# First attention of a fused two-layer decoder block rebuilt on keys-by-queries scores, with token rows and a slot table in place of filled slots

## The edit

The first attention is written anew, in the manner of layer 1's. All sixteen contexts are transposed ahead of the rounds. Scores are formed with keys on the partitions and queries in the columns, four heads at a time in four row groups of TensorE, one PSUM bank each. One VectorE instruction takes maxima over blocks of 32 keys; they are transposed, reduced once more and negated, laid out as rows by four small DMAs, and added to the scores by a matmul of one row against ones. One exponential handles all sixteen heads. Sums are matmuls with ones in four column groups, outputs are formed transposed in four column groups, and both are combined by a reciprocal of 128x512 and a product. The probabilities and the outputs are no longer transposed. The rounds are written out without a loop, in a pipeline of seven steps.

The normalised rows go once to DRAM in token order by a plain DMA; the indirect DMAs write only entries of eight bytes (token, weight) to a table that is cleared at the start. The tables of tiles are computed in the attention's block; the clearing of the partly filled slots is gone. The expert stage, also written out, loads each tile's entries with a DMA, and gathers the token rows with an indirect DMA from GpSimd. TensorE's work on a tile stays as it was.

```diff
-    slots_in = nc.dram_tensor("slots_in", [ZERO_ROW + P, SLOT_W], F32, kind="Internal").ap()
+    rows_in = nc.dram_tensor("rows_in", [B * P, H], F32, kind="Internal").ap()
+    table = nc.dram_tensor("table", [TABLE, 2], F32, kind="Internal").ap()
...
-    NB = B + 4
+    ROUNDS = B + 7
...
+            def lows(b):
+                sp.wait_ge(low_done, b + 1)
+                need(sp, less_done, b)
+                for g in range(HG):
+                    sp.dma_start(lowrow[HD0 * g:HD0 * g + 1, :].rearrange("o (n q) -> o n q", q=HD0),
+                                 low[16 * g:16 * g + 16, :]).then_inc(low_in, 16)
...
+                for c in range(2):
+                    pool.indirect_dma_start(out=table, out_offset=bass.IndirectOffsetOnAxis(
+                        ap=slot[:, p, c:c + 1], axis=0), in_=entry[:, p, c, :], in_offset=None).then_inc(sent[p], 16)
...
+            def scores(b):
+                p = b % 2
+                pe.wait_ge(qT_in, b + 1)
+                pe.wait_ge(kT_in, b + 1)
+                free(pe, "S", "S", b)
+                for g in range(HG):
+                    pe.matmul(S[:, g * 512:(g + 1) * 512], identb[:], mask4[:].rearrange("p a b -> p (a b)"),
+                              start=True, stop=False)
+                for c in range(HC):
+                    for g in range(HG):
+                        r = HD0 * g
+                        last = pe.matmul(S[:, g * 512 + c * P:g * 512 + (c + 1) * P], kT[r:r + HD0, p, c, :],
+                                         qT[r:r + HD0, p, c, :], start=False, stop=c == HC - 1, tile_position=(r, 0))
                 last.then_inc(s_done, 1)
-            def probs_t(b, p, g):
...
+            def less(b):
+                pe.wait_ge(low_in, 64 * (b + 1))
+                for g in range(HG):
+                    r = HD0 * g
+                    last = pe.matmul(S[:, g * 512:(g + 1) * 512], ones[r:r + 1, :], lowrow[r:r + 1, :],
+                                     start=False, stop=True, skip_group_check=True, tile_position=(r, 0))
+                last.then_inc(less_done, 1)
+            def sums(b):
...
+                    last = pe.matmul(N[r:r + HD0, :], ones[:, 0:HD0], PT[:, g, :], start=True, stop=True,
+                                     tile_position=(0, r))
+            def outputs(b):
...
+                for c in range(HC):
+                    for g in range(HG):
+                        r = HD0 * g
+                        last = pe.matmul(O[r:r + HD0, c * P:(c + 1) * P], V[:, b % 2, HG * c + g, :],
+                                         PT[:, g, c * P:(c + 1) * P], start=True, stop=True, tile_position=(0, r))
...
+            for i in range(ROUNDS):
+                go(project, i - 5)
+                go(turn_w, i - 6, 1)
+                go(scores, i - 3)
+                go(turn_w, i - 6, 2)
+                go(rank, i - 6)
+                go(outputs, i - 4)
+                go(turn_w, i - 6, 0)
+                go(x_turn, i - 2)
+                go(values, i - 2)
+                go(maxima_t, i - 3)
+                go(sums, i - 4)
+                go(x2_turn, i - 5)
+                go(queries, i - 2)
+                go(route, i - 5)
+                go(keys, i - 2)
+                go(less, i - 3)
...
+            def maxima(b):
+                dve.wait_ge(s_done, b + 1)
+                need(dve, max_t, b)
+                dve.tensor_reduce(part.rearrange("p (g n) -> p g n", g=HG),
+                                  S[:].rearrange("p (g n q) -> p g n q", g=HG, q=HD0), AX.X, ALU.max,
+                                  apply_transpose=True).then_inc(max_done, 1)
+            def inverses(b):
+                dve.wait_ge(sum_done, b + 1)
+                need(dve, OT_in, b)
+                dve.reciprocal(inv[:], N[:]).then_inc(inv_done, 1)
...
+            for i in range(ROUNDS):
+                run(normed_2, i - 5)
+                run(lowest, i - 3)
+                run(inverses, i - 4)
+                run(normed_1, i - 1)
+                run(outputs_in, i - 4)
+                run(abs_sum, i - 2)
+                run(places, i - 6)
+                run(stats_1, i)
+                run(first_pick, i - 5)
+                run(second_pick, i - 5)
+                run(residual, i - 4)
+                run(stats_2, i - 4)
+                run(maxima, i - 2)
...
@@ experts @@
-            for e in range(E):
-                pool.indirect_dma_start(out=slots_in, out_offset=bass.IndirectOffsetOnAxis(
-                    ap=idx[:, e:e + 1], axis=0), in_=zeros[:], in_offset=None).then_inc(padded, 16)
-            pool.wait_ge(padded, 16 * E)
+            for b in range(SLOT_TILES):
+                pool.wait_ge(ld_ids[b % 4], 16 * (b // 4 + 1))
+                need(pool, x_t, b - 1)
+                pool.indirect_dma_start(out=xg[:, b % 2, :], out_offset=None, in_=rows_in,
+                                        in_offset=bass.IndirectOffsetOnAxis(ap=ids[:, b, 0:1].bitcast(U32), axis=0)
+                                        ).then_inc(ld_xg[b % 2], 16)
```

More of the change, by code:

```diff
@@ L203, in layer0_attention @@
         slot = sb("slot", [P, 2, 2], U32)
[L204 to L231, removed]
+        cnt = sb("cnt", [P, E])
+        asum = sb("asum", [P, 2])
+        over = absn[:, 0:SLOT_TILES * E].rearrange("p (t e) -> p t e", e=E)
+        part_e = absn[:, 320:320 + SLOT_TILES * E].rearrange("p (t e) -> p t e", e=E)
+        who, first, last_e = (absn[:, 640 + 40 * k:640 + 40 * k + SLOT_TILES] for k in range(3))
+        S, T, F, O, N = bank("S", 4), bank("T"), bank("F"), bank("O"), bank("N")
+        ld_x, ld_ctx = sems("ld_x", 2), sems("ld_ctx", 2)
         ld_wq, ld_wkv, ld_w = sem("ld_wq"), sem("ld_wkv"), sem("ld_w")
@@ L280, in tbank @@
[L280 to L286, removed]
+        banks = {
+            "S": [("S", 3, exp_done)],
+            "T": [("W1", 6, w_done[1]), ("rk", 6, rank_in_done), ("xT", 2, xT_in), ("mT", 3, low_done), ("x2T", 5, x2T_in), ("R", 5, odds_done)],
+            "F": [("Y", 5, x2_done), ("W2", 6, w_done[2]), ("W0", 6, w_done[0]), ("V", 2, V_in), ("Q", 2, qT_in), ("K", 2, kT_in)],
+            "O": [("PV", 4, OT_in)],
+            "N": [("den", 4, inv_done)],
+        }
@@ new lines, in free, with __init__, mark, then @@
+        def free(eng, bk, kind, b):
+            users = banks[bk]
+            i = [k for k, _, _ in users].index(kind)
+            r = b + users[i][1]
+            while r >= 0:
+                i -= 1
+                if i < 0:
+                    i, r = i + len(users), r - 1
+                if 0 <= r - users[i][1] < B:
+                    eng.wait_ge(users[i][2], r - users[i][1] + 1)
+                    return
+        class Count:
+            def __init__(self, eng, s):
+                self.eng, self.s, self.n = eng, s, 0
+            def mark(self, ins):
+                ins.then_inc(self.s, 1)
+                self.n += 1
+                return self.n
+            def then(self, ins):
+                self.eng.wait_ge(self.s, self.mark(ins))
@@ L288, in layer0_attention, with run @@
+        def run(step, b, *args):
+            if 0 <= b < B:
+                step(b, *args)
+        pre_jobs = [("q", r) for r in range(HC)] + [("c", 0)] + [("kv", r) for r in range(2)] \
+            + [("o", r) for r in range(HC)] + [("g", 0)] + [("c", r) for r in range(1, HC)]
         block = stack.enter_context(nc.Block())
@@ L326, in _, with load @@
-            bodies(sp, NB, body, head=2, tail=3)
+            sp.wait_ge(zeroed, 1)
+            sp.dma_start(table.rearrange("(p a) c -> p (a c)", p=P), zero).then_inc(filled, 16)
+            def load(b):
+                e, rows_w = b // 2, slice(b % 2 * P, (b % 2 + 1) * P)
+                for k in range(3):
+                    need(sp, w_t[k], b)
+                sp.dma_start(wn[:, 0, :], W1[e][rows_w, :]).then_inc(ld_stage, 16)
+                sp.dma_start(wn[:, 1, :], W3[e][rows_w, :]).then_inc(ld_stage, 16)
+                sp.dma_start(wn[:, 2, :].rearrange("p (t n) -> p t n", n=P),
+                             W2[e][:, rows_w].rearrange("(t p) n -> p t n", p=P)).then_inc(ld_stage, 16)
@@ L327, in _, with rows @@
+            def rows(b):
+                sp.wait_ge(xn2_done, b + 1)
+                sp.dma_start(rows_in[b * P:(b + 1) * P, :], xn2[:]).then_inc(rows_out, 16)
+            for i in range(-0, ROUNDS):
+                run(rows, i - 5)
+                run(lows, i - 3)
+                run(load, i - 5)
+                run(abs_load, i - 1)
             sp.wait_ge(filled, 16)
+            sp.wait_ge(rows_out, 16 * B)
         @block.gpsimd
         def _(pool):
-            step = Steps(pool, pool_steps)
+            step = Count(pool, pool_steps)
@@ new lines, in _, with x_turn, keys @@
+            pe.wait_ge(pre_e, len(pre_jobs))
+            def x_turn(b):
+                pe.wait_ge(xn_done, b + 1)
+                free(pe, "T", "xT", b)
```

(172 more changed lines are left out.)

777 lines of the change are left out of this document (258 added, 519 removed).

## What the kernel has to compute

```python
# layer 0, attention: 16 heads of 32, causal, one context of 128 rows of width 128 per sequence
q  = layernorm(x) @ Wq.T                       # [b, 128, 512]
k, v = split(ctx @ Wkv_expand.T)               # [b, 128, 512] each
scores = where(causal, einsum('bhqd,bhkd->bhqk', q, k) / sqrt(32), min)
x  = x + einsum('bhqk,bhkd->bhqd', softmax(scores), v).merge_heads() @ Wout.T
# layer 0, experts: 8 experts, the two best of each token, FF = 256
h  = layernorm(x)
w  = sigmoid(h @ Wg.T);  top = top_k(w + bias, 2);  tw = w[top] / sum(w[top])
x  = x + sum over top of tw * (silu(h @ W1[e].T) * (h @ W3[e].T)) @ W2[e].T
# layer 1: attention with 32 query heads of 16 over 8 key heads, then a ternary-weight MLP
```

## Where the time went without the edit

| what | value |
|---|---|
| median of three runs | 1066.03 us |
| the profiled execution: its time, its span | 1069.41 us, 1067.6 us |
| busy share of the span: TensorE, VectorE, ScalarE, GpSimd | 90%, 55%, 44%, 31% |
| 200 to 380 us (attention rounds): busy TensorE, VectorE, ScalarE, GpSimd | 177.81, 111.88, 75.38, 40.66 us |
| granted TensorE clock, 200 to 380 us | 1.00 |
| first scores of attention start | 24.31 us |
| last projection of attention is added to X, from | 410.51 us |
| first matmul on a tile of the expert stage | 447.64 us |
| 430 to 680 us (experts): TensorE busy, granted clock | 226.27 us, 0.95 |
| instructions in the profile | 19057 |

### Its profile

The page is one execution under the profiler, slowest core; times in us unless marked ns, Lnnn a source line. Parts: engine busy times, 40 slices in busy tenths (PEclk is TensorE's granted clock), DMA queues, the critical chain, the costliest instruction groups (busy, mean ns, idle before and its releaser), DMA issues. The chain is left out here.

```text
span 1067.6 us, 19057 instructions
## 1 busy us (share of the span) xinstructions
PE 961.9 (90%) x5592; PEld 590.7 (55%) x5662; DVE 589.5 (55%) x1451; ACT 472.2 (44%) x782; POOL 328.0 (31%) x541
## 2 busy tenths in 40 slices
PE   5899999999999994299999999985888999999997
PEld 4778888788888872144444444442333444444443
DVE  0455656666566654333333432222368999999772
ACT  3244443344444331122222322231357888888863
POOL 1001221121223114300000000046247887666762
PEclk9799999999999987599999999996999999999999
DMA  9112322222232211424444443257131311000000
GB/s 326 51 51 64 107 93 70 70 70 70 72 108 101 71 51 41 171 83 126 123 125 120 120 128 103 79 117 108 21 42 23 51 41 32 22 16 18 22 20 30
DMA packets 57964, 84.22 MB, mean 79 GB/s; under 512 B 7848, under 2 KB 26792, under 8 KB 57904
## 3 DMA queue, kind: packets, MB, share of 16 engines
q1 hardware_dynamic: 50096, 64.26, 19.4%
q0 software_dynamic: 7808, 19.21, 8.0%
HBM read 57.68 MB, written 25.50 MB: 78 GB/s over the span
## 5 line engine op out<-in xcount | busy, mean ns | idle before, releaser
L952 PE MATMUL e_H<-W13T,e_xT 128*128 x312 | 144.1, 605 | 4.7 <-issue 4.4
L1233 POOL DMA_INDIRECT X<-slots_out,pos x16 | 26.6, 1665 | 268.0 <-POOLq L796 264.7
L576 ACT COPY R<-a_T 128x512 f32<-128x512 f32 x80 | 46.3, 584 | 117.0 <-PE a_T L451 116.4
L1592 DVE TRANSPOSE_TENSOR_REDUCE c_part<-c_S 128x64 f32<-128x2048 f32 x32 | 74.0, 2312 | 41.9 <-PE c_S L1339 41.9
L952 PEld LDWEIGHTS e_H<-W13T,e_xT 128*128 128x128 f32 x312 | 56.8, 192 | 66.8 <-issue 66.6
L1055 DVE SCALAR_TENSOR_TENSOR e_g<-e_H,e_wc,e_sg 128x256 f32<-128x256 f32 x39 | 18.9, 483 | 124.3 <-ACT e_sg L985 124.3
L442 PE MATMUL a_S<-a_kT,a_qT 32*128 32x128 f32 x512 | 75.7, 288 | 5.4 <-ACT a_qT L576 1.0
L669 DVE TENSOR_REDUCE a_mx<-a_S 128x4 f32<-128x512 f32 x64 | 44.1, 689 | 64.1 <-PE a_S L442 62.8
L966 PE MATMUL e_Y<-W2T,e_gT 128*128 x156 | 75.1, 604 | 1.4 <-DVE e_y L1063 1.4
L442 PEld LDWEIGHTS a_S<-a_kT,a_qT 32*128 32x128 f32 x512 | 63.2, 190 | 18.8 <-issue 18.8
L463 PEld LDWEIGHTS a_O<-a_V,R 128*128 128x128 f32 x512 | 65.8, 198 | 10.0 <-issue 7.9
(11 more groups left out here) (232 smaller groups left out, 1960.6 us busy)
## 6 DMA issues: line engine op xcount, KB each, us to landing
a_wn<-in_L_ffn_W SPq DMA_DIRECT2D x48, 256.0 KB, 3.0
e_xg<-slots_in SPq DMA_DIRECT2D x39, 264.0 KB, 2.8
slots_out<-e_y SPq DMA_DIRECT2D x39, 256.0 KB, 2.1
a_absn<-in_L_ffn_gate_w SPq DMA_DIRECT2D x16, 352.0 KB
e_wst<-in_L_ffn_gate_w SPq DMA_DIRECT2D x22, 256.0 KB, 2.7
out<-CTX SPq DMA_DIRECT2D x16, 256.0 KB, 2.0
X<-in_x SPq DMA_DIRECT2D x1, 3584.0 KB, 20.5
a_absn<-in_L_ffn_down_w SPq DMA_DIRECT2D x16, 176.0 KB
```

The lines of the kernel that those rows point to most:

```text
L576: act.copy(dst, src).then_inc(evac[kind], 1)
L952: last = pe.matmul(HB[1 - p][:], xT[:, 1 - p, c, :], at(W13T, e, c), start=(c == 0), stop=(c == HC - 1))
L1592: dve.tensor_reduce(part[:, b % 2, :, s, :], S[:].rearrange("p (g n q) -> p g n q", g=4, q=SLOT), AX.X, ALU.max, apply_transpose=True).the ...
```

## Timing with the edit

Run time went down by 9.1%.

The changed kernel took 968.67 us (median of four runs, 967.8 to 972.17) against 1065.42 us for the kernel before in the same comparison: a ratio of 0.9091, 95% interval 0.9061 to 0.9121, so 9% faster. The profiled execution had a span of 966.3 us, 101.3 us less than the 1067.6 us of before (the medians differ by 96.8 us).

What follows compares the result with a forecast made beforehand. TensorE was taken to bound the first attention. Savings of 70 us in its rounds, 10 between attention and experts and 4 in the experts gave 1066 - 84 = 982 us; the prediction was 983 us, range 957 to 1012.

Steps and rivals of the forecast that it cites:

- What bounds the stage: First attention: TensorE, busy 177.81 of 180 us, sets the round, so what a round loses there is gained sixteen times.
- The main cause: First attention: scores (5.6 us with masks) and outputs (3.6) run in four groups, falling to 2.3 and 1.1 us a round.
- The transpositions that go: First attention, TensorE: four transpositions of probabilities and one of outputs removed per round, 0.5 us each, 2.4 us.
- the sums and the subtraction that come: First attention, TensorE: added sums and subtraction cost 1.1 us each per round.
- The single prices: First attention, per round: scores 2.3 us, outputs, sums and subtraction 1.1 each, reciprocal 3 to 4, VectorE near 15.
- The step that was mis-sized: First attention: 17.5 us of TensorE a round, taken as 19 us because stalls were likely; 16 x 4.4 = 70 us saved.
- The seam: Between last projection and first expert tile, 37 us: eight clearing DMAs go, an entry load and a gather come; 10 us saved.
- The expert stage: Experts: they lose only loop overhead, 4 us saved.
- The way to the other side: First attention: new groups, sums and subtraction do not overlap; round 28 us, kernel about 1120 us; slower was given 0.05.

## Review

### Why the prediction was right

The prediction gave 983 us (its terms add up to 982), 957 to 1012; the kernel took 968.67 us. Point by point:

- **What bounds the stage.** It said that TensorE sets the round of the first attention, so that what a round loses there is gained sixteen times. That held before and after: the round went from 23.45 to 18.22 us with TensorE busy for 98.59 of 100 us, and 16 times the difference is 83.7 of the 84.3 us that the stage gained. With twenty transpositions a round put back on TensorE the round grew by 2.18 us and the profiled span by 34.7 us; with 2.7 us a round taken from VectorE (its reciprocal made a copy) the round stayed at 18.22 us and the kernel at 967.85 us.
- **The main cause.** The kernel is faster mainly because the passes of the scores and of the outputs go to different row or column groups of TensorE in turn and run side by side. The prediction priced them so, from layer 1. In a round the scores with their masks went from 5.6 to 2.07 us and the outputs from 3.35 to 1.01, together 5.9 us, more than the whole 5.23 us that the round lost. The transpositions that go (2.3 us) and the sums and the subtraction that come (2.07 us) nearly cancel. With every product of the attention kept out of the groups' overlap (same number of passes, other values) the round took 27.86 us and the kernel 1128.66 us, 160 us more than the changed kernel and 60 us more than the kernel before beside it (1068.29 us): without the overlap the rewritten attention loses. The sums and the subtraction alone then cost 6.9 us a round and not 2.1.
- **The single prices.** Scores with their masks 2.3 us forecast, 2.07 measured; outputs 1.1 and 1.01; sums and subtraction 1.1 each and 1.00 and 1.07; VectorE near 15 us a round, and 14.5. The reciprocal of 128x512 took 3.36 us where 3 to 4 were forecast, but the one row of 16 columns (0.24 us) does not tell what is paid once and what by column, so that hit is in part luck.
- **The step that was mis-sized.** It put TensorE's work at 17.5 us and added 1.5 us of stalls, because VectorE works in one order and there is one set of score banks. The measured round is 18.22 us. The stalls hardly exist: the one recurring wait is 0.24 us, ahead of the values, for ScalarE to empty their bank, and shortening VectorE's work by 2.7 us left the round as it was. TensorE's round is 0.7 us longer than the 17.5 for other reasons. The terms that it priced came out 0.3 us better in sum, counting the transposition of the context, 0.1 us, which left the round and was not priced. Against that, about 1 us was put at nothing: 0.4 us pass around that wait before the values start, the transposition of the maxima takes 0.20, the projection 3.54 instead of 3.44 and the keys 1.09 instead of 0.90, and 0.1 us is spread over the rest. The stalls were thus much too high and the work too low; that part of the two errors cancels is luck. The round that came 0.8 us below the 19 us of the forecast makes 12 of the 14 us by which the forecast was too high.
- **The seam.** Ten microseconds were forecast between the attention and the experts for the clearing DMAs that go. To the first matmul on an expert tile the gap shrank by 8.9 us, from 37.1 to 28.3. But to the first product with an expert's weights it shrank by only 3.9 us, from 40.75 (410.51 to 451.26) to 36.85 (326.21 to 363.06). In the changed kernel the load of all contexts is issued at 352.93 us, ahead of the first tile of layer 1's weights (353.83). VectorE waits for that tile until 360.34 us, 6.5 us after its issue where it was 3.0 before, and TensorE, which has transposed its first token tile at 354.46 us, waits until 361.81. That the load of the contexts is what delays the tile is read from the order of the issues; no run shows it.
- **The expert stage.** Four microseconds were forecast for the loops. From the first matmul on an expert tile to the end of the last tile 6.3 came; from the first product with an expert's weights to the last batch of the stage it is 11.3 us (251.43 to 240.14). Two tiles take 12.90 us in the looped code (565.61 to 578.51) and 12.17 us in the code written out (482.95 to 495.12). The loads of the tiles changed in the same step, and no run separates them from the loops. So the seam gave 6 us less than forecast and the experts 7 us more; that the two together (15.2 us) meet the forecast 14 is luck.
- **The way to the other side.** It said that if the groups did not overlap, a round would cost 28 us and the kernel take about 1120 us. The kernel without any groups side by side gave 27.86 us and 1128.66 us. The price was right, and the condition did not come true.

Two of the rows of the kernel before that the 5.6 us come from, a mask and the scores of four heads in one row group (0.32 and 1.08 us to the next start, four times a round with small differences):

```profile
356.55 0.39 PE L440 MATMUL a_S<-a_mask,identb 128*128 128x512 bf16 x1
356.87 1.15 PE L442 MATMUL a_S<-a_kT,a_qT 32*128 32x128 f32 x8
```

The timeline of TensorE in the expert stage of the kernel before, at its start and in its middle, where the second tile takes 6.82 us and the first 6.08:

```profile
451.26 5.20 PE L952 MATMUL e_H<-W13T,e_xT 128*128 x8
...
565.61 0.39 PE L959 MATMUL e_W<-identb,e_wq 128*128 128x128 bf16 x4
...
571.69 0.39 PE L959 MATMUL e_W<-identb,e_wq 128*128 128x128 bf16 x4
...
574.98 3.69 PE L952 MATMUL e_H<-W13T,e_xT 128*128 x8 [0.30 <-issue]
578.51 0.39 PE L959 MATMUL e_W<-identb,e_wq 128*128 128x128 bf16 x4
```

and of the kernel after, at the stage's start and in its middle:

```profile
361.81 0.60 PE L989 MATMUL e_W<-identb,e_wq 128*128 128x128 bf16 x4 [6.23 <-DVE e_wq L1054]
...
363.06 4.92 PE L982 MATMUL e_H<-W13T,e_xT 128*128 x8
...
482.95 0.39 PE L989 MATMUL e_W<-identb,e_wq 128*128 128x128 bf16 x4
...
495.12 0.39 PE L989 MATMUL e_W<-identb,e_wq 128*128 128x128 bf16 x4
```

On the overlap, the trace speaks first: eight passes of 512 columns took 3.44 us in the whole array, 1.07 us in four row groups and 1.00 us in four column groups, factors of 3.2 and 3.4. The Trainium skill says in "TensorE: Matmul & The Clock Gate", Part 3 (Measured speedup vs the span model), that four row tiles of 32 rows with 512 columns were measured at 3.07 times the speed; this case agrees in kind, and its row groups, with one row in use each, are a little above at 3.2. The same skill's "TensorEngine Tiling (Array Packing)", Key Properties, says that a change of tiling mode drains TensorE; this case is in line with it at a small price: with the subtraction in the whole array the keys ahead of it took 1.00 us instead of 1.09, and the projection behind it 3.43 instead of 3.54.

### What to carry to other kernels

Where TensorE sets the round, count its passes by what runs side by side: order the instructions so that neighbours lie in different row or column groups, since the same 64 passes in the other loop order cost 3 us a round. Extra matmuls are then cheap: here those for the sums and the subtraction of maxima cost 2.1 us a round, about what the removed transpositions had cost (2.3 us), where in the whole array they cost 6.9. Price a new batch from another stage of the same kernel that already has its form, and do not add stalls for an engine that is 80% busy unless its row shows waiting for it.

### What the runs showed of the hardware

- Order alone changed the overlap: 32 passes of 128 columns took 1.11 us with neighbours in different row groups, 2.75 us group by group, and 3.77 us all in one row group. For column groups the first two are 1.01 and 2.39 us.
- The whole-array batches on both sides of the subtraction took about 0.1 us more each with the subtraction in row groups than with it in the whole array (keys 1.09 against 1.00 us, projection 3.54 against 3.43).
- Products of 32 rows, all in one row group, cost no less than products of 128 rows: 3.77 us for 32 passes against 3.57 for the queries'.
- VectorE's reciprocal took 3358 ns for 128x512, where a copy of the same shape from the same bank took 692 ns.
- The total and the mean granted clock moved together between runs of one kernel: with the twenty transpositions added, 1002.74 us at 0.974 and 1012.07 us at 0.963.
